# Splitting the last softmax group by keys and finishing block six before it

## The diff under test

The last group's exponents are taken as all four sets of rows with 256 columns each, one instruction for each chunk of keys, and its weighted values are made in two runs, one for each. The scores of the last group come after the weighted values of group 13 (the end of block six) on TensorE; before, they came ahead of them. VectorE transposes and normalises block six before it adds block five's attention, and copies its features (ScalarE did before); TensorE flips block six ahead of the first run of last values and puts block six's old sums in before the second run. Its projection follows the second run.

```diff
--- before.py
+++ after.py
@@ -486,14 +486,15 @@
             add_feed_forward(1)
             for s in range(SUBS - 2):
                 turn_outputs(s)
-                if s == SUBS - 3:
-                    ahead = dve.mark_branch_hint_location()
-                    flag = general["flagged"](dve)
                 features_out(s)
                 if s + RING < SUBS:
                     turn(s + RING)
+                if s == SUBS - 3:
+                    turn_outputs(SUBS - 2)
                 add_attention(s)
-            turn_outputs(SUBS - 2)
+            ahead = dve.mark_branch_hint_location()
+            flag = general["flagged"](dve)
+            features_out(SUBS - 2)
             turn_outputs(SUBS - 1)
             general["vector"](dve, flag, ahead)
 
@@ -576,6 +577,15 @@
                 nc.scalar.activation(probs[:, n % E_RING, half].rearrange("p g m -> p (g m)"), score_slot(2 * n + half).rearrange("p g n -> p (g n)"),
                                      ACT.Exp, bias=mem["shift"][:, 0:1], scale=SCORE_SCALE).then_inc(sem["exp_done"], 1)
 
+            def last_exponents(c):
+                n, first = GROUPS - 1, 2 * ((2 * GROUPS - 1) % SCORE_SLOTS)
+                act.wait_ge(sem["scores_done"], 2 * GROUPS)
+                if c == 0:
+                    act.wait_ge(sem["pv_done"], n - E_RING + 1)
+                nc.scalar.activation(probs[:, n % E_RING].rearrange("p h g m -> p (h g) m")[:, :, c * POS:(c + 1) * POS], bank[:, first:first + QUADS, c * POS:(c + 1) * POS],
+                                     ACT.Exp, bias=mem["shift"][:, 0:1], scale=SCORE_SCALE).then_inc(sem["exp_done"], 1)
+
+
             def last_features(s):
                 act.wait_ge(sem["o_flipped"], s + 1)
                 act.wait_ge(sem["projected"], s - 1)
@@ -588,9 +598,9 @@
 
 
             def last_blocks():
-                for s in (SUBS - 2, SUBS - 1):
-                    last_features(s)
-                    last_sums(s)
+                last_sums(SUBS - 2)
+                last_features(SUBS - 1)
+                last_sums(SUBS - 1)
 
             act.wait_ge(sem["ones_ready"], 1)
             load_table(ACT.Silu)
@@ -625,9 +635,11 @@
                     spread_values(1)
             act.wait_ge(sem["tables_loaded"], 2)
             load_table(ACT.Exp)
-            for n in range(GROUPS):
+            for n in range(GROUPS - 1):
                 for half in range(2):
                     exponents(n, half)
+            for c in range(CHUNKS):
+                last_exponents(c)
             general["scalar"](act, last_blocks)
 
 
@@ -772,6 +784,27 @@
                 last.then_inc(sem["pv_done"], 1)
 
 
+            def last_scores():
+                for c in range(CHUNKS):
+                    for g in range(QUADS):
+                        rows = slice(g * QUAD, (g + 1) * QUAD)
+                        to = score_slot(2 * GROUPS - 2 + g // 2)[:, g % 2, c * POS:(c + 1) * POS]
+                        last = nc.tensor.matmul(to, keys(SUBS - 1)[rows, HALVES - 1, c], queries(SUBS - 1)[rows, HALVES - 1], start=True, stop=True)
+                    last.then_inc(sem["scores_done"], 1)
+
+
+            def last_values(c):
+                s, h = SUBS - 1, HALVES - 1
+                pe.wait_ge(sem["exp_done"], 2 * GROUPS - 1 + c)
+                for g in range(QUADS):
+                    rows = slice(g * QUAD, (g + 1) * QUAD)
+                    out = sub_bank(s)[rows].rearrange("p (j t) -> p j t", j=NJ)[:, :, h * BLOCK_TOK:(h + 1) * BLOCK_TOK]
+                    last = nc.tensor.matmul(out, weighted(s, h, c, g), probs[:, (GROUPS - 1) % E_RING, g // 2, g % 2, c * POS:(c + 1) * POS],
+                                            start=(c == 0), stop=(c == CHUNKS - 1))
+                if c == CHUNKS - 1:
+                    last.then_inc(sem["pv_done"], 1)
+
+
             def flip_outputs(s):
                 pe.wait_ge(sem["o_normed"], s + 1)
                 nc.tensor.transpose(flip_area(s), o_nat[:, s % 2], mem["ident"]).then_inc(sem["o_flipped"], 1)
@@ -784,18 +817,20 @@
                 nc.tensor.matmul(project_area(s), mem["wu"], o_feat[:, 0, (s % 2) * P:(s % 2 + 1) * P], start=True, stop=True).then_inc(sem["projected"], 1)
 
             def old_sums(s):
-                pe.wait_ge(sem["exp_done"], 2 * GROUPS)
+                pe.wait_ge(sem["exp_done"], 2 * GROUPS - 2 if s == SUBS - 2 else 2 * GROUPS - 1)
                 pe.wait_ge(sem["ff_added"], TILES)
                 nc.tensor.matmul(project_area(s), mem["ident"], y_sum[:, s * P:(s + 1) * P], start=True, stop=False)
 
 
             def project_onto_sums(s):
-                pe.wait_ge(sem["tail_copied"], s - (SUBS - 2) + 1)
+                if s == SUBS - 1:
+                    pe.wait_ge(sem["tail_copied"], 1)
+                else:
+                    pe.wait_ge(sem["o_copied"], s + 1)
                 nc.tensor.matmul(project_area(s), mem["wu"], o_feat[:, 0, (s % 2) * P:(s % 2 + 1) * P], start=False, stop=True).then_inc(sem["projected"], 1)
 
 
             def last_blocks():
-                project_onto_sums(SUBS - 2)
                 flip_outputs(SUBS - 1)
                 project_onto_sums(SUBS - 1)
 
@@ -831,7 +866,7 @@
             pe.wait_ge(sem["exp_done"], 1)
             scores(1, (1,))
             down(1)
-            for n in range(2, GROUPS):
+            for n in range(2, GROUPS - 1):
                 s, h = divmod(n, HALVES)
                 if n == GROUPS - 2:
                     ahead = pe.mark_branch_hint_location()
@@ -842,12 +877,17 @@
                     flip_outputs(s - 2)
                 if h == 1 and 2 <= s < SUBS - 1:
                     project(s - 2)
+            weighted_values(GROUPS - 3)
+            pe.wait_ge(sem["exp_done"], 2 * GROUPS - 3)
+            last_scores()
             project(SUBS - 3)
             weighted_values(GROUPS - 2)
-            weighted_values(GROUPS - 1)
+            flip_outputs(SUBS - 2)
+            last_values(0)
+            old_sums(SUBS - 2)
             flag = general["flagged"](pe)
-            flip_outputs(SUBS - 2)
-            old_sums(SUBS - 2)
+            last_values(1)
+            project_onto_sums(SUBS - 2)
             old_sums(SUBS - 1)
             general["tensor"](pe, flag, ahead, last_blocks)
 
```

## The program it belongs to

```python
xn = layernorm(x)
q = einsum('bse,oe->bso', xn, wq) + bq
qh = q.reshape(HEADS, b, s, hd)          # kh = vh = qh
scores = einsum('hbqd,hbkd->hbqk', qh, kh) / sqrt(128)
out = einsum('hbqk,hbkd->hbqd', softmax(scores), vh).reshape(b, s, emb)
attn = einsum('bse,oe->bso', out, wu) + bu
h = silu(tlin(xn, w1)) * tlin(xn, w2)
h = gelu(tlin(h, h1)); h = gelu(tlin(h, h2))
return x + attn + tlin(h, w3)            # tlin: a scaled product with ternary weights
```

## The kernel as it stood

| what | value |
|---|---|
| time, median of 3 runs | 93.73 us (93.43 to 93.78) |
| the profiled execution: its time | 94.0 us |
| the profiled execution: span of its slowest core | 92.1 us |
| spans of the 8 cores | 90.9 to 92.1 us |
| TensorE matmul busy | 81.7 us (89%) |
| ScalarE busy | 70.7 us (77%) |
| VectorE busy | 64.7 us (70%) |
| granted TensorE clock, by core | 0.990 to 1.000 |
| exponents, 32 of 128x1024 | 32.4 us busy |

### Profiler output for the unedited kernel

How to read it: one execution, slowest core, us unless ns; L and a number is a source line. 1 busy time by engine, 2 the same in 40 slices (tenths; PEclk the granted TensorE clock), 3 DMA queues, 4 the chain that set the end, 5 groups by cost and what they waited for, 6 DMA issues and landing times.

```text
span 92.1 us, 1728 instructions; the slowest of 8 cores (90.9 to 92.1 us)
## 1 busy us (share of the span) xinstructions
PE 81.7 (89%) x630; PEld 55.0 (60%) x630; DVE 64.7 (70%) x139; ACT 70.7 (77%) x100; POOL 23.7 (26%) x34
## 2 busy tenths in 40 slices
PE   3965999989999999999999989789999995989950
PEld 3733887558888888877767665345453543545430
DVE  2379697999678799999444798158798886162730
ACT  6016479999985997765564999999999997999330
POOL 1042679994007899900000000000000000000000
PEclk9999999999999999999999999999999999999995
DMA  2969999300000005545690005500504235400102
GB/s 52 216 131 331 292 334 340 133 0 0 7 0 0 0 6 49 48 38 49 113 384 7 0 0 228 228 0 0 235 25 203 91 143 192 150 0 11 60 14 57
DMA packets 12428, 9.60 MB, mean 104 GB/s; under 512 B 8832, under 2 KB 9984, under 8 KB 12160
## 3 DMA queue, kind: packets, MB, share of 16 engines
q1 hardware_dynamic: 12416, 9.45, 34.9%
HBM read 4.20 MB, written 0.52 MB: 51 GB/s over the span
## 4 chain that ended last, share of the span: by engine, by line
PE 46%; ACT 31%; issue 8%; DMA 7%; DVE 4%; SPq 1%; POOL 0%; ACTq 0%
PE bank L704 31%; ACT probs L576 27%; DMA raw<-in_weights 7%; PE bank L680 4%; DVE up_lo L329 2%; PE bank L718 2%; PE bank L748 2%; PE bank L661 2%; DVE hf L322 2%; ACT probs L540 2%; ACT L505 1%; PE bank L770 1%; PE bank L794 1%; PE bank L650 1%; PE bank L789 0%
## 5 line engine op out<-in xcount | busy, mean ns | idle before, releaser
L576 ACT ACTIVATE probs<-bank,shift 128x1024 f32<-128x1024 f32 x32 | 32.4, 1155 | 0.8 <-PE bank L748 0.7
L770 PE MATMUL bank<-probs,hf 128*32 128x256 f32 x256 | 17.2, 385 | 0.1
L558 ACT ACTIVATE bank<-bank,small 128x512 f32<-128x512 f32 x16 | 10.6, 660 | 7.0 <-PE bank L704 7.0
L704 PE MATMUL bank<-up_hi,w_hi 128*128 128x512 f32 x32 | 13.0, 406 | 0.3 <-DVE up_lo L329 0.3
L704 PE MATMUL bank<-mid_hi,w_hi 128*128 128x512 f32 x32 | 12.9, 403 | 0.0
L704 PE MATMUL bank<-up_lo,w_hi 128*128 128x512 f32 x32 | 12.5, 391 | 0.0
L704 PE MATMUL bank<-mid_lo,w_hi 128*128 128x512 f32 x32 | 12.5, 390 | 0.0
L770 PEld LDWEIGHTS bank<-probs,hf 128*32 128x32 f32 x256 | 6.9, 109 | 5.2 <-ACT probs L576 0.6
L396 DVE STREAM_TRANSPOSE rows<-q_parts 128x256 f32<-128x256 f32 x16 | 9.3, 664 | 0.0
L341 DVE TENSOR_TENSOR up_lo<-bank,up_hi 128x512 fp32r<-128x512 f32 x8 | 5.4, 681 | 3.4 <-ACT up_hi L567 3.3
L404 DVE STREAM_TRANSPOSE o_tok<-bank 128x512 f32<-128x512 f32 x8 | 5.7, 708 | 3.0 <-PE bank L770 3.0
(11 more groups left out here) (85 smaller groups left out, 132.3 us busy)
## 6 DMA issues: line engine op xcount, KB each, us to landing
raw<-in_weights SPq DMA_DIRECT2D x2, 1024.0 KB, 10.1
mid_hi<-rows SPq DMA_DIRECT2D x4, 512.0 KB, 3.1
xn_hi<-rows SPq DMA_DIRECT2D x2, 512.0 KB, 3.3
xn_lo<-rows SPq DMA_DIRECT2D x2, 512.0 KB, 3.3
rows<-in_x SPq DMA_DIRECT2D x2, 256.0 KB, 4.0
raw<-in_weights SPq DMA_DIRECT2D x2, 256.0 KB, 9.1
y_sum<-in_xT SPq DMA_DIRECT2D x1, 512.0 KB, 9.4
hf<-v_flat SPq DMA_DIRECT2D x16, 32.0 KB, 2.5
```

What stands on the lines that cost most here:

```text
L558: nc.scalar.activation(hidden_bank(n), hidden_bank(n), ACT.Gelu, scale=scales[:, (2 + layer) * KB + b:(2 + layer) * KB + b + 1]).then_inc( ...
L576: nc.scalar.activation(probs[:, n % E_RING, half].rearrange("p g m -> p (g m)"), score_slot(2 * n + half).rearrange("p g n -> p (g n)"), A ...
L704: last = nc.tensor.matmul(hidden_bank(n), w_hi[:, at + i * HID:at + i * HID + P], h[:, u, i], start=(i == 0 and part == 0), stop=(i == KB ...
L770: last = nc.tensor.matmul(out, weighted(s, h, c, g), probs[:, n % E_RING, g // 2, g % 2, c * POS:(c + 1) * POS], start=(c == 0), stop=(c = ...
```

## A guess before measuring

The prediction took ScalarE's exponents, then one serial tail, to bound the kernel's end. A second run ending 0.7 us later, less 0.1 us in the tail, gave +0.6 us: 94.3 us, range 93.5 to 94.8.

## Timing with the edit

Slower: a run takes 0.66% more time than it did.

The changed kernel takes 94.41 us (median of 9 runs, 94.05 to 94.79); the kernel before takes 93.73 us in the same comparison (9 runs, 93.43 to 94.08). The ratio is 1.0066, 95% interval 1.0041 to 1.0091: slower by 0.4 to 0.85 us.

The account below looks back on a forecast made before the run.

Parts of the forecast that it names:

- Slower, by 0.6 us, 94.3 us: Whole kernel: +0.7 us before the tail, -0.1 us in it, +0.6 us; slower by over 0.5% at chance 0.53.
- The last scores move behind block six's weighted values, so the exponents end 0.6 us later: Last scores on TensorE: block six's values hold it 1.0 us, scores end near 84.3 us, last exponent near 86.4 us.
- TensorE gets a dense queue, and the second run ends 0.7 us later: TensorE before the second run of last values: queued work starts it near 86.9 us, ends it 87.6, before 86.9.
- The halved last run gains 0.4 us: Work behind the last exponent: last weighted values halved, about 0.65 us instead of 1.07 us, a gain of 0.4 us.
- If the scores are not delayed, the kernel takes 93.3 us: Other side: TensorE does block six's values in time it now waits, so the halved last run gives its full 0.4 us.
- Taking block six out of the tail gives under 0.1 us: Tail to last sum: block six's flip, copy, sum leave; VectorE's steps and flip set time, so under 0.1 us.

## Review

### Why the prediction was right, and where its terms were off

The main cause of the slowdown: the change finishes block six in front of the last group's second run of values on TensorE, and the queue of matmuls there has no gap left. Call the time from the start of block five's flip to the start of block seven's transposition, when the last values are ready, the distance; it grew from 4.56 to 5.08 us. What shows it: with the last scores alone put back to their old place, the exponents ended 0.57 us earlier and the kernel did not gain, at 94.60 us (ratio 1.0092 against 1.0066) and a distance of 5.33 us. With only block six's old sums moved from between the two runs of last values to behind them, the exponents stayed late and the kernel took 93.99 us (ratio 1.0033, distance 4.70 us).

The timelines add up. Ahead of the last run the queue takes in block six's flip (0.26 us, start to start: from its start to that of what follows), the first half run (0.57 us) and the old sums (0.42 us), and it loses two waits of before: 0.14 us for a slot ahead of the scores, and 0.15 us on the step from block six's last values to what follows, which took 1.15 us with a wait for the exponents and now takes 1.00 us without one. So the last run starts 0.96 us later, and as it is a half run, it is through 0.43 us sooner: 0.53 us in all, the growth on core 0 (4.55 to 5.08 us).

- "Slower, by 0.6 us, 94.3 us": measured 94.41 us, ratio 1.0066 (1.0041 to 1.0091). Direction, size and range held. That the size came out so near is in part luck: the trace has 0.31 to 0.52 us for the distance and the tail together, and the rest of the measured 0.62 us stands in no step of the sum.
- "The last scores move behind block six's weighted values, so the exponents end 0.6 us later": measured 0.56 to 0.58 us on every core. But this was not what set the end. The second run began 0.42 us after its exponents were there.
- "TensorE gets a dense queue, and the second run ends 0.7 us later": right in kind, 0.53 us measured. Two terms of the sum were mis-sized, and nearly cancel. The first half run was put at 0.65 us, its busy time; start to start it took 0.57 us, since the next matmul starts before its last one ends. The old sums were put at 0.3 us and took 0.42 us. The excess comes from the others: the steps up to the new flip and the flip itself were 0.10 us shorter than in the sum, the start of the second run was rounded up by 0.05 us, and that run was put at 0.7 us and lasted 0.64 us.
- "The halved last run gains 0.4 us": the gain shows behind the last exponent only when TensorE is idle as that exponent ends. Last exponent to transposition took 1.19 us before, 1.13 us in the changed kernel, where the queue ate the gain, and 0.76 us with the old sums behind the last values. The split alone, in the old order, took the distance from 4.56 to 4.27 us and the kernel to 93.51 us (ratio 0.9983, 0.9962 to 1.0004, so not clear of no gain at all).
- "If the scores are not delayed, the kernel takes 93.3 us": false as stated. With the scores on time and block six still in front, the kernel took 94.60 us. Block six had to stay behind as well: that is the split alone, with its 93.51 us.
- "Taking block six out of the tail gives under 0.1 us": from the last transposition to the last sum it gave 0.08 us on core 0 (3.06 to 2.98 us), 0.19 us on core 4 and nothing on the other six, where VectorE's three steps and the flip already set the tail. Block six's work at the end was nearly free, and it was moved to where it costs.

Each piece put in also splits TensorE's stream of narrow weights. The flip and the old sums use 128x128 weights between runs with 128x32 ones. A half run took 0.41 us start to start when another half run followed and 0.57 us when the old sums did, and a flip took 0.16 us when the old sums followed and 0.26 us when a run of values did. The Trainium skill, TensorEngine Tiling (Array Packing), Key Properties, says that changing the tiling mode, and not just the tile, drains TensorE. These rows agree in direction, with 0.12 to 0.16 us for a run and 0.10 us for a flip; that it is the drain and nothing else in the switch was not tried apart.

The Trainium skill, Perfetto Trace Analysis, Optimizing Scalar/DVE Operations, says that breaking up instructions may let work be completed sooner when Scalar or Vector aren't saturated but cause bubbles elsewhere. Here ScalarE's last two instructions were cut another way and not made smaller (2.12 us together either way); what was broken up is the run that waits for them. The traces agree on the bubble as the condition: TensorE could have begun the last run of the kernel before 0.27 us earlier (84.68 + 0.88 = 85.56 us, against 85.83 us), and the split alone brought 0.29 us.

What stays open: repeated runs put the changed kernel (0.62 us by the ratio against 0.31 to 0.52 us from the trace) and the three others told of in this part (scores put back, old sums behind, split alone) some 0.1 to 0.35 us above what their distances and tails add up to on the slowest or the usual core. That is mostly within the intervals, but always to the same side. A further kernel, with block six ahead but one whole last run, took 95.68 us, of which 0.4 to 1.0 us has no place in its trace.

### What to carry to other kernels

Before work is moved ahead of the last exponents, add up the queue of the engine that must do both, start to start, and compare it with the time at which the awaited input arrives. An engine that looks as if it waits may have little to give: the trace of the kernel before shows 0.56 us of idle weight loading in front of the last run, and 0.27 us of it could be had. Work behind the critical run that hides under another engine's chain is nearly free where it is; ahead of that run it costs its time as soon as the queue has no gap. Where two waits lie side by side, each hides the other in a trace, so undo one at a time.

### What the runs showed of the hardware

- The exponents by keys, over four banks with 256 columns each, took as long as those over two banks: in the same order of work, the last two lasted 2.12 us together either way.
- Weighted values with 128x32 weights, 16 matmuls: 0.88 us start to start before another such run, 1.00 us before a 128x128 flip; for 8 matmuls 0.41 and 0.57 us. A 128x128 flip: 0.16 us before another 128x128 matmul, 0.26 us before a run with 128x32 weights.
- With whole exponents and block six ahead, the flip behind TensorE's branch began 0.67 us after its input on core 0 (0.49 to 1.10 us on the 8 cores, 0.05 to 0.15 us in the other kernels), and the tail, from the last transposition to the last sum, took 3.42 to 4.01 us on the 8 cores against 2.97 to 3.16 us in the other kernels. The cause is open.
